# Output bias in two attention stages: POOL add to the residual rows, or a bf16 product in PSUM

### What does this kernel compute?

```python
# L0_xattn and L1_xattn (16 heads of 8; L0 causal), from the context ctx_1024
out = jnp.einsum('bhqk,bkhd->bqhd', attn, vh).reshape(B, Tq, D)
return out @ Wo + bo
# L1_attn (latent attention: 16 heads of 64)
y = jnp.einsum('bhts,bshl->bthl', att, v).reshape(Bv, Tv, N_HEAD * LATENT)
return y @ Wo + bo
...
x = _layernorm(x + _L1_attn_ref(x, ...), axis=-1)
x = _layernorm(x + _L1_xattn_ref(x, ctx_1024, ctx_1024, ...), axis=-1)
```

### Which lines change?

POOL's additions to the residual rows are gone in all three stages. At setup DVE splits the bias row, which stands on 32 partitions of PSUM, into three bf16 parts, and puts part k on partition k of `bo_3` (the first three columns of the identity select them; the other 29 partitions are zero). PE then adds it to the projection in PSUM by one more product with a bf16 matrix of ones, contraction over 32 partitions: once for each bank of 4 tiles in cross attention (512 columns), once for each tile in latent attention (128 columns). DVE's residual add waits for the load of the residual rows in place of POOL's add.

```diff
+def stack_row(dve, nc, c, whole, parts, rests, stacked, done):
+    nc.vector.tensor_copy(parts[0], whole).then_inc(done, 1)
+    dve.wait_ge(done, 1)
+    nc.vector.tensor_tensor(rests[0], whole, parts[0], ALU.subtract).then_inc(done, 1)
+    dve.wait_ge(done, 2)
+    nc.vector.tensor_copy(parts[1], rests[0]).then_inc(done, 1)
+    dve.wait_ge(done, 3)
+    nc.vector.tensor_tensor(rests[1], rests[0], parts[1], ALU.subtract).then_inc(done, 1)
+    dve.wait_ge(done, 4)
+    nc.vector.tensor_copy(parts[2], rests[1]).then_inc(done, 1)
+    nc.vector.tensor_scalar(stacked, parts[0], c.ident[0:32, 0:1], None, ALU.mult).then_inc(done, 1)
+    dve.wait_ge(done, 6)
+    for k in (1, 2):
+        nc.vector.scalar_tensor_tensor(out=stacked, in0=parts[k], scalar=c.ident[0:32, k:k + 1], in1=stacked,
+                                       op0=ALU.mult, op1=ALU.add).then_inc(done, 1)
+        dve.wait_ge(done, 6 + k)
...
# cross attention: setup, POOL, DVE, PE
-                nc.vector.tensor_copy(bo_all[:, :], proj[1][:, 0:128]).then_inc(b_ready, 1)
+                stack_row(dve, nc, c, proj[1][0:32, 0:128], [p[:, :] for p in bo_parts],
+                          [num[0:32, 0, 0:P], num[0:32, 1, 0:P]], bo_3[:, :], bo_split)
+                nc.vector.memset(ones_b[:, :], 1.0).then_inc(b_ready, 1)
...
-            def bias_residual(n):
-                pool.wait_ge(res_loaded, DMA * n + DMA)
-                nc.gpsimd.tensor_tensor(x_res[:, :, :], x_res[:, :, :],
-                                        bo_all[:, :].unsqueeze(1).to_broadcast([P, T, P]), ALU.add)\
-                  .then_inc(res_biased, 1)
...
-                if positive(n):
-                    bias_residual(n - 1)
...
-                    dve.wait_ge(res_biased, n + 1)
+                    dve.wait_ge(res_loaded, DMA * n + DMA)
...
                 for t in range(HALF):
-                    ins = nc.tensor.matmul(proj[h][:, P * t:P * t + P],
-                                           o_n[:, HALF * h + t, :, :].rearrange("p b q -> p (b q)"), wo_p[:, :],
-                                           start=True, stop=True)
-                ins.then_inc(o_ps, 1)
+                    nc.tensor.matmul(proj[h][:, P * t:P * t + P],
+                                     o_n[:, HALF * h + t, :, :].rearrange("p b q -> p (b q)"), wo_p[:, :],
+                                     start=(t == 0), stop=False, skip_group_check=True)
+                nc.tensor.matmul(proj[h][:, :], ones_b[:, :], bo_3[:, :].unsqueeze(1).to_broadcast([32, HALF, P]),
+                                 start=False, stop=True, skip_group_check=True).then_inc(o_ps, 1)
...
# latent attention: setup, POOL, DVE, PE
-                    nc.vector.tensor_copy(bo_all[:, :], score[1][:, 0, 0:P]).then_inc(b_ready, 1)
+                    stack_row(dve, nc, c, score[1][0:32, 0, 0:P], [p[:, :] for p in bo_parts],
+                              [x_res[0:32, 1, 0, :], x_res[0:32, 1, 1, :]], bo_3[:, :], bo_split)
+                    nc.vector.memset(ones_b[:, :], 1.0).then_inc(b_ready, 1)
...
-            def bias_residual(n, i, u, half):
-                if half == 0:
-                    pool.wait_ge(res_loaded[u], DMA * (i + 1))
-                part = x_res[:, u, HALF * half:HALF * half + HALF, :]
-                nc.gpsimd.tensor_tensor(part, part, bo_all[:, :].unsqueeze(1).to_broadcast([P, HALF, P]), ALU.add)\
-                  .then_inc(res_biased, 1)
...
-                for half in range(2):
-                    bias_residual(n, i, u, half)
...
-                    dve.wait_ge(res_biased, 2 * n + 2)
+                    dve.wait_ge(res_loaded[u], DMA * (i + 1))
...
-                    ins = nc.tensor.matmul(y_ps, o_lo, wo_s[:, 0, m, :], start=False, stop=(m == WO_CHUNKS - 1))
+                    nc.tensor.matmul(y_ps, o_lo, wo_s[:, 0, m, :], start=False, stop=False)
+                ins = nc.tensor.matmul(y_ps, ones_b[:, :], bo_3[:, :], start=False, stop=True)
                 ins.then_inc(y_done, 1)
```

More of the change, by code:

```diff
@@ L209, in cross_attention @@
         bv_w = sb("bv_w", [P, P])
-        bo_all = sb("bo_all", [P, P])
+        bo_parts = [sb(f"bo_part{k}", [32, P], BF16) for k in range(3)]
+        bo_3, ones_b = sb("bo_3", [32, P], BF16), sb("ones_b", [32, P], BF16)
         x_sb = sb("x", [P, 2, T, P])
@@ L252, in cross_attention @@
             sem, ("recs_out", "recs_in", "recip_done", "normed", "res_done", "stat_done", "mv_done"))
-        res_biased, eps_done, rstd_done, ln_done = map(sem, ("res_biased", "eps_done", "rstd_done", "ln_done"))
+        bo_split, eps_done, rstd_done, ln_done = map(sem, ("bo_split", "eps_done", "rstd_done", "ln_done"))
         passed = sem("passed")
@@ L430, in group @@
                     normalise(n - 2)
-                if positive(n):
-                    bias_residual(n - 1)
             run_groups(pool, group)
             deviations(GROUPS - 2)
-            bias_residual(GROUPS - 1)
             normalise(GROUPS - 2)
```

### What does the profiler show before the change?

How to read it: one execution, slowest core, us unless ns; L and a number is a source line. 1 busy time by engine, 2 the same in 40 slices (tenths; PEclk the granted TensorE clock), 3 DMA queues, 4 the chain that set the end, 5 groups by cost and what they waited for, 6 DMA issues and landing times. The chain is left out here.

```text
span 1792.9 us, 44128 instructions
## 1 busy us (share of the span) xinstructions
PE 1359.2 (76%) x16853; PEld 901.3 (50%) x16853; DVE 1183.1 (66%) x3016; ACT 679.0 (38%) x1026; POOL 528.2 (29%) x571
## 2 busy tenths in 40 slices
PE   2899368888865654479999999999367777754997
PEld 1666334545534543346666666666234444433554
DVE  5888536676765843258888788877446776745665
ACT  1333146455531111134444444444155555511221
POOL 4577700243243212000220122021200432341665
PEclk9999779899985555689999999999689999966888
DMA  1122235455524600321231221120244556322222
GB/s 47 48 75 77 80 84 125 111 148 144 114 86 118 200 13 7 89 57 36 61 73 31 57 61 48 28 60 14 67 95 120 144 134 140 100 88 65 88 82 65
DMA packets 204987, 146.88 MB, mean 82 GB/s; under 512 B 18740, under 2 KB 177699, under 8 KB 204804
## 3 DMA queue, kind: packets, MB, share of 16 engines
q1 hardware_dynamic: 162692, 122.46, 27.3%
q10 hardware_dynamic: 41600, 20.97, 4.2%
q0 software_dynamic: 512, 0.85, 0.2%
HBM read 70.52 MB, written 26.74 MB: 54 GB/s over the span
## 5 line engine op out<-in xcount | busy, mean ns | idle before, releaser
L538 DVE TRANSPOSE_TENSOR_REDUCE l_xattn_mt<-l_xattn_score 128x32 f32<-128x1024 f32 x128 | 159.1, 1243 | 111.9 <-PE l_xattn_score L692 110.3
L479 ACT ACTIVATE l_xattn_prob<-l_xattn_score 128x1024 f32<-128x1024 f32 x128 | 131.0, 1024 | 190.5 <-PE l_xattn_score L707 190.5
L1998 ACT ACTIVATE l_attn_oT_hi<-l_attn_o_turned 128x512 f16<-128x512 f32 x128 | 76.1, 594 | 140.9 <-PE l_attn_o_turned L2269 140.9
L692 PE MATMUL l_xattn_score<-q_st,k_st 128*64 128x256 f16 x1024 | 89.1, 301 | 35.9 <-DMA k_st<-l_xattn_k_lo 27.0
L1943 POOL TENSOR_SCALAR l_attn_var_eps<-l_attn_mv 128x8 f32<-128x8 f32 x8 | 2.0, 248 | 384.8 <-DVE l_attn_mv L2118 384.8
L415 POOL TENSOR_SCALAR l_xattn_var_eps<-l_xattn_mv 128x8 f32<-128x8 f32 x16 | 9.7, 608 | 333.9 <-DVE l_xattn_mv L584 333.9
L707 PE MATMUL l_xattn_score<-l_xattn_lower,of_own 128*128 128x512 bf16 x256 | 85.1, 417 | 24.1 <-DVE l_xattn_lower L549 23.1
L2007 ACT ACTIVATE l_attn_prob<-l_attn_score 128x1024 f32<-128x1024 f32 x64 | 65.6, 1024 | 97.3 <-PE l_attn_score L2231 97.3
L549 DVE TENSOR_TENSOR l_xattn_lower<-l_xattn_mc,neg_own 64x1024 bf16<-64x1024 bf16 x128 | 95.5, 746 | 4.4
L2061 DVE TRANSPOSE_TENSOR_REDUCE l_attn_mt<-l_attn_score 128x32 f32<-128x1024 f32 x64 | 79.4, 1241 | 27.1 <-PE l_attn_score L2214 26.6
L2095 DVE TENSOR_TENSOR l_attn_oT_lo<-l_attn_o_turned,l_attn_oT_hi 128x512 f16<-128x512 f32 x128 | 87.5, 684 | 14.7 <-ACT l_attn_oT_hi L1998 14.7
(11 more groups left out here) (369 smaller groups left out, 3553.8 us busy)
## 6 DMA issues: line engine op xcount, KB each, us to landing
q_st<-l_xattn_q_hi SPq DMA_DIRECT2D x128, 64.0 KB
k_st<-l_xattn_k_hi SPq DMA_DIRECT2D x32, 256.0 KB, 5.1
l_xattn_num<-l_xattn_av SPq DMA_DIRECT2D x32, 256.0 KB, 5.1
l_xattn_x_res<-after_l_attn ACTq DMA_DIRECT2D x16, 512.0 KB, 4.0
l_xattn_rec<-l_xattn_recs SPq DMA_DIRECT2D x64, 128.0 KB
after_l_xattn<-l_xattn_y SPq DMA_DIRECT2D x16, 512.0 KB, 6.8
l_ffn_x<-after_l_xattn SPq DMA_DIRECT2D x32, 256.0 KB, 2.8
l_xattn_x<-after_l_attn ACTq DMA_DIRECT2D x12, 512.0 KB, 4.6
```

Of the source, the lines that this page charges most:

```text
L479: nc.scalar.activation(prob[:, t2, :], score[t2][:, :, :].rearrange("p a c -> p (a c)"), ACT.Exp)\
L538: nc.vector.tensor_reduce(mt[:, :], score[t2][:, :, :].rearrange("p a (c q) -> p (a c) q", q=32), AX.X, ALU.max, apply_transpose=True).the ...
L692: ins = nc.tensor.matmul(s[64 * b:64 * b + 64, f // 2, 256 * (f % 2):256 * (f % 2) + 256], k_st[:, u, f, tok], q_st[:, u, f, :, tok], star ...
```

### How long did it take before?

| | us |
|---|---|
| time before, median of 3 runs | 1783.71 (1779.39 to 1792.55) |
| time of the profiled execution | 1794.66 |
| its span | 1792.9 |
| mean granted TensorE clock in it | 0.86 |
| PE busy | 1359.2 (76%) |
| PE weight load busy | 901.3 (50%) |
| DVE busy | 1183.1 (66%) |
| ACT busy | 679.0 (38%) |
| POOL busy | 528.2 (29%) |

### Faster or slower?

New time over old: 1.0135, so slower.

The kernel after the change takes 1810.83 us (median of 4 runs, 1806.64 to 1814.13) against 1786.85 us before (4 runs, 1779.39 to 1792.55). The ratio is 1.0135, interval 1.0086 to 1.0185: slower by 24 us, where +10 us was forecast and the range ended at 1809.

What follows compares the result with a forecast made beforehand. PE was taken to bound latent attention and, in cross attention, to share a ring with DVE and ACT. Products and setup, 3.8 + 3.4 + 4.2 = 11.4 us, less 1 to 2 us, gave about +10 us: 1794 us, range 1780 to 1809.

Steps and rivals of the forecast that it cites:

- POOL's adds are off the path and give back next to nothing: All three stages: POOL is not waited for, so removing its 57.7 us of work should give back next to nothing.
- the 1 to 2 us that the forecast took off for a less disturbed DVE and DMA: Whole kernel: a gain of 1 to 2 us, subtracted from the 11.4 us of added costs.
- PE bounds latent attention, so what it gains in work is paid in full: Latent attention: PE is busy 96.75 us of 100 at full clock, so all its added work lies on the path.
- 64 small products at 0.06 us, 3.8 us: Latent attention: one 128-column bias product a tile, 0.06 us each, adds 3.8 us, all on the path.
- 32 wide products in cross attention at 0.21 us, half hidden by PE's slack, 3.4 us: Both cross-attention stages: 512-column bias products take 6.7 us of PE, about half counted because PE has slack: 3.4 us.
- Setup, 1.4 us in each of three stages, 4.2 us: Setup of each stage: eight small dependent DVE instructions and a memset replace one copy, some 1.4 us more each, 4.2 us.
- Slower in earnest only if the wide products run at half clock in cross attention: Cross attention: each product, 0.42 us or more, delays its tile in full: 22 us, 1806 us; slower by over 1%: 0.29.

### Why was the prediction wrong?

The prediction was 1794 us, +10 us, within 1780 to 1809; measured were 1810.83 us, +24 us on 1786.85 us (ratio 1.0135, interval 1.0086 to 1.0185). Of the 17 us between forecast and measurement, 3 us are that the forecast started from 1783.71 us, the median of three runs of the kernel before, and a fourth run moved it; the other 14 us are the change's.

**Main cause: the shape of the added product in latent attention.** The bias product uses 32 rows of PE's array (`32*128` in the profile) and its neighbours 128 (`128*128`), and each tile pays for going to 32 rows and back. In the timeline of latent attention, from the last projection product to the next value projection, it is 0.50 us before, 0.80 us with the 32-row product, 0.55 us with the same product made with 128 rows (three of them filled, the others zero), 0.80 us with 32 rows in fp16, and 0.86 us with two 32-row products in a row. Over the 64 tiles the loop, from the first to the last row maximum of the stage, grew from 477.0 to 492.8 us, and with 128 rows it fell to 478.8 us and the kernel from 1810.8 to 1795.9 us. Code that is the same there agrees within 4 us from kernel to kernel: 477.0, 476.8 and 478.6 us without the product, 492.8, 493.8 and 496.8 us with one 32-row product. The Trainium skill, TensorEngine Tiling (Array Packing), section Key Properties, says "Mode switching requires drain"; the trace agrees with a price at the switch, 0.09 to 0.10 us into 32 rows and about as much out of it, and 0.04 to 0.05 us more on the transposes behind. That the array drains there is not seen in the trace, only that it costs. The Trainium skill, TensorE: Matmul & The Clock Gate, section Why this matters for your kernels, says that a single product with K=32 takes as long as one with K=128. The trace agrees for a product that follows one of its own shape (0.06 us either way), and not at the borders.

Step by step:

- *POOL's adds are off the path and give back next to nothing.* Right in the total: with the adds gone and no product in their place in cross attention, and latent attention as before, the kernel took 1795.3 us, still more than the 1786.7 us before. Its two longer setups explain 4.6 of these 8.6 us, so no gain shows, nor do the 1 to 2 us that the forecast took off for a less disturbed DVE and DMA. But the adds did disturb DVE, more than the rows read had shown. DVE's `lower` product, usually 0.68 us, took 1.21 us on average in the 14 cases (of 128) in which it met POOL's add, and the group fell from 95.5 to 88.2 us. The Trainium skill, SBUF — State Buffer, section Who interferes with whom, says that a DVE instruction with two SBUF inputs contends with a GpSimd instruction that reads SBUF; this pair is of that kind, and the trace agrees. POOL's layernorm reads SBUF too, and beside it the product took only 0.71 us (24 meetings), so how long it is held up differs much. These lines of the kernel before show one such meeting (POOL's add at 479.26 us, the product that began during it):

```profile
479.26 2.36 POOL L408 TENSOR_TENSOR l_xattn_x_res<-l_xattn_x_res,l_xattn_bo_all 128x1024 f32<-128x1024 f32 x1 [0.37 <-DMA l_xattn_x_res<-after_l_attn]
480.81 1.35 DVE L549 TENSOR_TENSOR l_xattn_lower<-l_xattn_mc,neg_own 64x1024 bf16<-64x1024 bf16 x1
```

- *PE bounds latent attention, so what it gains in work is paid in full.* Right, or nearly: the timeline's 0.30 us a tile are 19 us over 63 tiles, and the loop grew by 15.8 us in the changed kernel, and by 19.8 us with only latent attention changed.
- *64 small products at 0.06 us, 3.8 us.* **This is the term that failed.** It took the pitch of a product inside a run of its own shape. Measured were 15.8 / 63 = 0.25 us a tile, four times as much, 16 us. With 128 rows the term would have held, as near as one execution tells: 478.8 - 477.0 = 1.8 us, and 0.05 us a tile in the timeline. A sign of the price stood in the trace of before, in the same tile. Value projections (`128*128`) start 0.22 us apart, but the product behind the last of them, which has another shape (`128*32`), starts 0.31 us after it, and so in the median of 63 such places. There the columns change and not the rows, so it is a sign and no proof:

```profile
953.55 0.38 PE L2198 MATMUL l_attn_bank<-l_attn_wv_s,l_attn_xT_hi 128*128 128x512 f16 x1
953.77 0.38 PE L2199 MATMUL l_attn_bank<-l_attn_wv_s,l_attn_xT_lo 128*128 128x512 f16 x1
954.08 0.31 PE L2224 MATMUL l_attn_extra<-ident,l_attn_mt 128*32 128x64 f32 x4
```

- *32 wide products in cross attention at 0.21 us, half hidden by PE's slack, 3.4 us.* The price on PE was too low here as well. In the timeline the product starts 0.207 us after the last projection product and the next matmul 0.315 us after it, where before that matmul came after 0.205 us: 0.32 us for one, 10 us for 32, where the forecast had 6.7 us. Leaving out the products moved the median from 1800.7 to 1795.3 us, 5.5 us, which fits half of it hidden, but the intervals overlap and the share is not shown.
- *Setup, 1.4 us in each of three stages, 4.2 us.* Too small: 2.28 us each, 6.8 us. The estimate took a memset's 0.17 us for each small instruction. The casts and subtractions take 0.21 to 0.28 us, and with the waits the next starts up to 0.32 us after one; the last two instructions of the split take 0.71 us together.
- *Slower in earnest only if the wide products run at half clock in cross attention.* The time came out beyond that case's 1806 us, for another reason: the largest part of the loss was made in latent attention at a clock of 0.99.

Summed from the measured terms, 15.8 + 6.8 + 5.5 = 28 us against 24 us measured. Against the forecast's terms these are 12.0, 2.6 and 2.1 us more.

What stays open is what the two kinds of stage do to each other. With latent attention put back as it was before the change the kernel took 1800.7 us (+14.9 us), with cross attention put back instead 1815.9 us (+29.2 us), together 44 us where the whole change costs 24 us. The changed cross-attention stages took 347.5 to 353.9 us (the first) and 335.1 to 344.4 us (the second) in the profiled executions of four kernels that have the 32-row product in them, and the second took less where less of it was at the lower clock: 335.1 us with 86 us at 1.2 GHz (granted clock 0.87), and 344.4 us with 106 us (0.85). Some 10 us of a total can go that way. Why a variant gets more or less of the lower clock was not found.

### What carries over to other kernels?

Before a small product is added to a run of matmuls on a full PE, compare the tile shape that the profile shows for it (`32*128`) with that of its neighbours: with another number of rows it cost 0.30 us here, with the same number 0.05 us, and filling up with zero rows took the difference away, 14 us of the loop. Price an added instruction from a row in which one such instruction stands between neighbours like those it will get, not from the middle of a run of its own kind. A short chain of dependent instructions in a setup that all engines wait for is paid in full, here 2.28 us for each of three, while the 57 us of POOL work that it replaced bounded nothing.

### What did the runs show of the hardware?

- Going from 128*128 to 32*128 and back on PE: 0.15 us and 0.16 us between starts in place of 0.056 us each, whether the product is bf16 or fp16; a second 32-row product behind the first starts 0.06 to 0.07 us after it.
- A POOL add with two SBUF inputs lengthened a DVE product with two SBUF inputs from 0.68 us to 1.21 us on average over 14 meetings in the kernel before, 1.63 us at the most there; beside POOL's one-input layernorm (24 meetings) it took 0.71 us.
- The parts of one change, timed alone, gave +14.9 and +29.2 us and together +24 us. A loop of the same code agreed within 4 us from kernel to kernel (492.8 to 496.8 us), a cross-attention stage within 10 us, so that here a stage measured in its own loop says more than a difference of totals.
